# Another order of work for the last four graphs of a pre-norm graph attention layer

## The diff under test

The fetch of g-4 from DRAM goes into the buffer `turned` and no longer into `attn_t`, and the attention of g-4 reads it there. TensorE turns the tiles of g-2 ahead of the attention of g-4, makes the attentions of g-4, g-3 and g-2 in a row, and puts the products with `Wo` of g-4 and g-3 behind them, the latter between the first and the second turned tile of g-1. ScalarE puts three copies of turned tiles between the exponentials of g-1, and the roundings of g-4, g-3 and g-2 behind the exponentials. VectorE's list is reordered to suit.

```diff
+        last_by_squares = graphs - BY_PE - 1
+        def last_squares(graph):
+            return turned[:, (graph - 1) % 2, :, :, :]
...
             def fetch_last(graph):
+                sp.wait_ge(s_aside[(graph - 1) % ASIDE_RING], squares * landed(graph - 1, ASIDE_RING))
                 place = graph % ASIDE_RING
                 sp.wait_ge(s_aside[place], squares * landed(graph, ASIDE_RING))
-                sp.wait_ge(s_av, graph - 1)
-                sp.dma_start(attn_t[:, graph % 2, :, :, :].rearrange("p i h n -> p (i h n)"),
+                sp.dma_start(last_squares(graph).rearrange("p i h n -> p (i h n)"),
                              aside[place]).then_inc(s_fetched_last, DMA)
...
             def attend_tile(graph, ps, t):
+                squares_in = last_squares(graph) if graph == last_by_squares else attn_t[:, graph % 2, :, :, :]
...
                 pe.wait_ge(s_biased, quads * g)
-                pe.wait_ge(s_fetched_last, DMA)
-                attend_to(g - 4, av_bank(g - 4))
                 for t in range(tiles):
                     pe.wait_ge(s_attn, tiles * (g - 2) + t + 1)
                     turn_tile(g - 2, t, t)
+                pe.wait_ge(s_fetched_last, DMA)
+                attend_to(g - 4, av_bank(g - 4))
                 pe.wait_ge(s_last_act, 3)
                 attend_to(g - 3, av_bank(g - 3))
-                pe.wait_ge(s_out, g - 5)
-                product_out(g - 4, o_bank(g - 4))
-                product_out(g - 3, o_bank(g - 3))
 
                 pe.wait_ge(s_last_act, 5)
                 pe.wait_ge(s_last_dve, 1)
                 pe.wait_ge(s_out, g - 4)
                 attend_to(g - 2, av_bank(g - 2))
-                for n, t in enumerate(LAST_TILES):
-                    if n < tiles - 1:
-                        pe.wait_ge(s_last_scaled, n + 1)
-                    else:
-                        pe.wait_ge(s_attn, tiles * (g - 1) + 1)
-                    turn_tile(g - 1, n, t)
+                product_out(g - 4, o_bank(g - 4))
+                pe.wait_ge(s_last_scaled, 1)
+                turn_tile(g - 1, 0, LAST_TILES[0])
+                product_out(g - 3, o_bank(g - 3))
+                pe.wait_ge(s_last_scaled, 2)
+                turn_tile(g - 1, 1, LAST_TILES[1])
+                pe.wait_ge(s_attn, tiles * (g - 1) + 1)
+                turn_tile(g - 1, 2, LAST_TILES[2])
...
             # copy_tile, on ScalarE and on VectorE
-                act.wait_ge(s_av, graph - 1)
+                act.wait_ge(s_av, graph - 1 if graph - 2 != last_by_squares else graph - 3)
...
             # ScalarE
-                exponentials(g - 1, range(8))
+                exponentials(g - 1, range(3))
+                copy_tile(g - 3, 2, 2)
+                exponentials(g - 1, range(3, 9))
+                copy_tile(g - 2, 0, 0)
+                exponentials(g - 1, (9, 10))
+                copy_tile(g - 2, 2, 2)
+                exponentials(g - 1, (11,))
                 round_o(g - 4)
-                copy_tile(g - 3, 2, 2)
-                copy_tile(g - 2, 0, 0)
                 round_o(g - 3)
-                exponentials(g - 1, (8,))
-                copy_tile(g - 2, 2, 2)
-                exponentials(g - 1, (9, 10, 11))
                 round_o(g - 2)
...
             # VectorE
+                copy_tile(g - 2, 1, 1)
                 rest_of_o(g - 4)
-                copy_tile(g - 2, 1, 1)
-                rest_of_o(g - 3)
-                make_out(g - 4)
                 invert(g - 1)
                 factors(g - 1)
                 normalise_last(g - 1, LAST_TILES[0])
+                rest_of_o(g - 3)
                 normalise_last(g - 1, LAST_TILES[1])
+                make_out(g - 4)
+                rest_of_o(g - 2)
                 make_out(g - 3)
-                rest_of_o(g - 2)
                 copy_tile(g - 1, 2, LAST_TILES[2])
```

More of the change, by code:

```diff
@@ L301, in _ @@
                 step(s)
-            fetch_last(graphs - BY_PE - 1)
+            fetch_last(last_by_squares)
             for graph in range(graphs - 7, graphs):
@@ L502, in attend_tile @@
                                             v_rows[:, graph % V_RING, c:c + head],
-                                            attn_t[:, graph % 2, :, t * quads + j, :],
+                                            squares_in[:, :, t * quads + j, :],
                                             start=True, stop=True)
@@ L914, in copy_tile @@
                 dve.wait_ge(s_last_t, (BY_PE - (graphs - graph)) * tiles + n + 1)
-                dve.wait_ge(s_av, graph - 1)
+                dve.wait_ge(s_av, graph - 1 if graph - 2 != last_by_squares else graph - 3)
                 nc.vector.tensor_copy(attn_tile(graph, t), squares_of(last_bank(TILE_BANKS[graphs - graph][n]))
```

## The program it belongs to

```python
h = relu(layernorm(x))
q, k, v = h @ Wq.T, h @ Wk.T, h @ Wv.T + bv            # 12 heads
a = einsum('bnhd,bmhd->bhnm', q, k) * 384**-0.5 + adj[:, None]
a = softmax(where(all(a == 0, -1), -inf, a)); a = nan_to_num(a)
out = x + einsum('bhnm,bmhd->bnhd', a, v) @ Wo.T + bo
```

## The kernel as it stood

| | |
|---|---|
| time, median of three runs | 1115.52 us (1113.96 to 1116.38) |
| profiled execution: time, span | 1114.65 us, 1112.8 us |
| busy: TensorE, VectorE, ScalarE, GpSimd | 98%, 95%, 80%, 74% |
| stretch 1094 to 1098 us: TensorE, VectorE, ScalarE busy | 2.11, 1.49, 1.93 of 4 us |
| stretch 1098 to 1102 us: the same | 4.00, 1.98, 2.78 of 4 us |
| granted TensorE clock in both stretches | 1.00 |

### Profiler output for the unedited kernel

How to read it: one execution, slowest core, us unless ns; L and a number is a source line. 1 busy time by engine, 2 the same in 40 slices (tenths; PEclk the granted TensorE clock), 3 DMA queues, 4 the chain that set the end, 5 groups by cost and what they waited for, 6 DMA issues and landing times.

```text
span 1112.8 us, 37846 instructions
## 1 busy us (share of the span) xinstructions
PE 1089.6 (98%) x12324; PEld 1023.4 (92%) x12324; DVE 1055.8 (95%) x4235; ACT 886.4 (80%) x3858; POOL 826.5 (74%) x1159
## 2 busy tenths in 40 slices
PE   6799999999999999999999999999999999999997
PEld 5789999999999999999999999999999999999996
DVE  5899999999999999999999999999999999999986
ACT  4888888887887887888788788788888878878875
POOL 5677777877877877877877777777778778778753
DMA  6377787787787777777877877877877877877763
GB/s 189 108 233 236 231 266 233 233 269 224 242 263 221 253 252 228 257 248 226 261 240 231 264 230 234 264 232 232 269 226 237 264 228 244 261 229 241 238 200 132
DMA packets 147379, 260.56 MB, mean 234 GB/s; under 512 B 16240, under 2 KB 131184, under 8 KB 147184
## 3 DMA queue, kind: packets, MB, share of 16 engines
q1 hardware_dynamic: 129328, 160.62, 45.0%
q10 hardware_dynamic: 17856, 97.53, 28.5%
HBM read 134.61 MB, written 123.47 MB: 232 GB/s over the span
## 4 chain that ended last, share of the span: by engine, by line
PE 93%; ACT 3%; DVE 2%; issue 1%; POOL 1%; DMA 0%; ACTq 0%; POOLq 0%
PE ps_turn L440 70%; PE ps_scores L491 10%; PE ps_turn L501 8%; PE ps_turn L453 5%; ACT probs L703 2%; DVE scores L861 1%; ACT qk_t L676 0%; POOL h_rows L329 0%; PE ps_scores L532 0%; DMA x_in<-in_x 0%; PE ps_turn L609 0%; PE ps_scores L453 0%; PE ps_scores L440 0%; POOL rstd L322 0%; DVE probs L923 0%
## 5 line engine op out<-in xcount | busy, mean ns | idle before, releaser
L703 ACT ACTIVATE probs<-scores,minus_max 128x128 f32<-128x128 f32 x1536 | 597.8, 394 | 108.0 <-DVE minus_max L861 108.0
L345 POOL TENSOR_TENSOR probs<-probs,factor 128x512 f32<-128x512 f32 x381 | 385.9, 1041 | 263.0 <-DVE factor L894 263.0
L861 DVE CUSTOM_DVE_ANT_0 scores<-ps_scores,adj_in 128x128 f32<-128x128 f32 x1536 | 334.5, 286 | 3.5 <-PE ps_scores L491 2.9
L703 ACT ACTIVATION_READ_ACCUMULATOR probs<-scores,minus_max 128x1 f32 x1536 | 295.1, 192 | 0.0
L879 DVE STREAM_TRANSPOSE turned<-probs 128x1536 f32<-128x1536 f32 x125 | 221.8, 1774 | 0.4 <-POOL probs L345 0.4
L870 DVE TENSOR_REDUCE max_abs<-scores 128x12 f32<-128x1536 f32 x128 | 221.7, 1732 | 0.0
L440 PE MATMUL ps_turn<-h_hi,w_k_hi 128*128 128x256 f32 x576 | 167.5, 291 | 4.8 <-DVE h_lo L848 3.2
L440 PE MATMUL ps_turn<-h_hi,w_q_hi 128*128 128x256 f32 x576 | 167.2, 290 | 4.7 <-DVE h_lo L848 4.7
L440 PE MATMUL ps_turn<-h_hi,w_q_lo 128*128 128x256 f32 x576 | 162.5, 282 | 0.0
L440 PE MATMUL ps_turn<-h_lo,w_q_hi 128*128 128x256 f32 x576 | 162.3, 282 | 0.0
L440 PE MATMUL ps_turn<-h_lo,w_k_hi 128*128 128x256 f32 x576 | 161.8, 281 | 0.0
(11 more groups left out here) (84 smaller groups left out, 2370.0 us busy)
## 6 DMA issues: line engine op xcount, KB each, us to landing
aside<-turned SPq DMA_DIRECT2D x500, 192.0 KB, 4.9
attn_t<-aside ACTq DMA_DIRECT2D x124, 768.0 KB, 5.8
x_in<-in_x SPq DMA_DIRECT2D x128, 192.0 KB, 6.5
out_rows_dram<-out_rows SPq DMA_DIRECT2D x128, 192.0 KB, 4.3
adj_in<-in_adj SPq DMA_DIRECT2D x128, 64.0 KB, 5.2
attn_t<-aside SPq DMA_DIRECT2D x1, 768.0 KB, 5.4
w_q<-in_L_gnn_Wq SPq DMA_DIRECT2D x1, 576.0 KB, 5.3
w_k<-in_L_gnn_Wk SPq DMA_DIRECT2D x1, 576.0 KB, 6.5
```

Source lines behind the costliest of these rows:

```text
L345: nc.gpsimd.tensor_tensor(probs[:, b, of, :], probs[:, b, of, :], factor[:, b, of].unsqueeze(2).to_broadcast([128, quads, nodes]), ALU.mul ...
L703: last = nc.scalar.activation(probs[:, b, h, :], scores[:, b, h // quads, h % quads, :], ACT.Exp, scale=-1.0, bias=minus_max[:, b, h // qu ...
L861: last = nc.vector.tensor_tensor_reduce(out=scores[:, graph % 2, t, j, :], in0=ps_scores[j][:, t * nodes:(t + 1) * nodes], in1=adj_in[:, p ...
```

## Timing with the edit

The kernel needs nearly the same time, 0.17% less.

The changed kernel takes 1113.78 us (median of 22 runs, 1112.92 to 1114.44); before, in runs beside it, 1115.53 us (22 runs, 1113.96 to 1117.53). The ratio is 0.9983, 95% interval [0.9976, 0.9989]: clearly faster, by 1.75 us between the medians and by under 0.2%. The profiled execution took 1114.1 us, its span is 1112.3 us.

A forecast was written before the change was run, and what follows sets the result against it. Inputs, not work, bound TensorE's last 20 us. From squares at 1095.9, attentions, gap, products and turned tiles reach about 1103.5 instead of 1105.3, the rest as before: 1.5 to 2 us off, 1113.7 us, between 1112.4 and 1115.1.

The forecast's parts named there:

- the fetch starts no earlier: Last fetch of g-4's squares: released by their write to DRAM, not the dropped attention wait; TensorE gets them at about 1095.9.
- ScalarE's part: ScalarE at the end: twelve exponentials at 0.39 and three copies at about 0.48 without pause, ending near 1097.7 instead of 1101.5.
- The 1.46 us that the twelve transposes of g-2 were to take off TensorE's path: TensorE's hole ahead of the fetched squares: the twelve transposes move into it, taking 1.46 us off its path.
- The prediction's sum: TensorE from 1095.9: three attentions to 1098.4, gap about 0.5, product to 1100.5, turned tiles and product to about 1103.5, before 1105.3.
- the squares as the last thing that TensorE waits for ahead of the attention of g-4: TensorE ahead of g-4's attention: transpose inputs normalised by then, about one tile a microsecond; squares arrive at about 1095.9.
- The gap of about 0.5 us ahead of the product of g-4: TensorE after three attentions, at 1098.4: waits about 0.5 until g-4 is rounded and its remainder made.
- The feared case: VectorE's end: squares 2 us later delay rounding, last inversion and normalisation behind them; about 1117.8 us; chance of slower 0.05.
- nothing before 1090 us changes: Kernel ahead of its end: nothing before 1090 changes; the expected 1.5 to 2 us comes off the end.

## Afterwards

### Why the prediction was right in time and direction, and which of its steps missed

**The main cause.** In the old order TensorE, and through a rounding also ScalarE, stood still until the fetched squares of g-4 (its turned 32 by 32 blocks, back from DRAM) had landed. In the new order both have other work in that time: over the end of the kernel, from the attention of g-5 to VectorE's last output, TensorE's idle time fell from 3.12 to 1.32 us. What shows it: with the fetch left out the old kernel fell from 1115.20 to 1113.89 us (ratio 0.9988 [0.9979, 0.9996]), while the changed kernel did not get faster (1114.20 us without the fetch, 1113.78 with it; its end in the trace 19.94 and 19.92 us). The change took 1115.53 to 1113.78 us, ratio 0.9983 [0.9976, 0.9989]; its end in the trace fell by 1.92 us counted from the attention of g-5 and by 1.46 counted from that of g-6 (TensorE's wait between the two, for the squares of g-5, was 0.87 us in this execution and 0.42 before).

**Time and direction held.** 1113.7 us was forecast, between 1112.4 and 1115.1, with a gain of 1.5 to 2 us, under 0.2%; it was 1113.78. Two points on the way were near as well: from the attention of g-5, the product of g-4 was forecast at 10.8 us and started at 10.66, the first attention tile of g-1 at 15.4 and 15.31.

**That the fetch starts no earlier held.** It still waits for the write of its own squares to DRAM, 7.3 us in the changed kernel's queue, and was issued 3.65 us after the attention of g-6 before and 3.67 after. The wait on an attention that the change drops had been over 2.7 us before the fetch was issued.

**ScalarE's part held.** Twelve exponentials and three copies without a pause were put at 6.1 us; they ran from 1092.94 to 1099.0. The copies of g-2 could go between them because the fetched squares of g-4 no longer lie in the buffer (`attn_t`) that these copies write, and because TensorE had turned the tiles by then. With ScalarE's old list put back in the changed kernel the time was 1116.68 us, 1.5 us slower than before: ScalarE waited 2.16 us for the attention of g-4 while four exponentials stood behind, and TensorE waited 2.6 us for its copies. The Trainium skill says in "Perfetto Trace Analysis", section "Tensor Engine Instruction (MATMUL, LD_WEIGHTS)", that the queues of ScalarE, VectorE and GpSimd are strictly first in, first out; the trace agrees, with those 2.16 us.

**The 1.46 us that the twelve transposes of g-2 were to take off TensorE's path held in size, by the medians.** They moved into the hole, and the attention of g-3 behind them started 8.59 us after the attention of g-5 instead of 10.07 (10.33 instead of 11.35 from that of g-6). With the transposes put back behind the attention of g-4 the time was 1115.27 us against 1115.20 for the kernel before, so that their place ahead of it is worth about 1.5 us by the medians; the trace of one execution of that kernel, with a fetch of 4.5 us instead of 5.4, shows 0.64.

**But the gain does not lie where the transposes left.** The product of g-4 starts 10.86 us after the attention of g-5 before and 10.66 after (12.14 and 12.40 from the attention of g-6), so hardly earlier if at all: the attention of g-2 is made ahead of it now, and the product waits for ScalarE, as the rounding of g-4 stands behind all exponentials. The prediction's sum has both. The gain shows behind that start, where the stretch to the first attention tile of g-1 fell from 6.36 to 4.65 us. It has two parts:

- The attention of g-2 is done by then, in time that TensorE would else spend waiting. With the products of g-4 and g-3 put back ahead of it, TensorE waited 1.36 us for the remainder of g-4 instead of 0.49, and the stretch was 5.55 us instead of 4.65: 0.90 us. The time of that kernel was 1114.89 us against 1115.40 before, ratio 0.9995 [0.9986, 1.0004].
- The normalised tiles of the last graph are there when TensorE comes to turn them. The stretch was 6.36 us in the old kernel, with or without the fetch, and 5.55 us in the changed kernel with the products put back: 0.81 us. Of it, 0.57 us is TensorE's wait for the second normalised tile, still there without the fetch (0.58). No run separates this part from the rest of the change.

**The step that missed: the squares as the last thing that TensorE waits for ahead of the attention of g-4.** The inputs of the transposes were to be normalised by then. Instead TensorE waited 0.28 and 0.34 us for GpSimd's normalised tiles of g-2 and came to that attention at 1097.37, about half a microsecond after the fetch had landed (1091.39 plus 5.4 is 1096.8). It cost nothing here: the attention ended at 1098.23, and ScalarE, which rounds its result, was busy with exponentials until 1098.99.

**The gap of about 0.5 us ahead of the product of g-4 held**: 0.49 us. The feared case, squares that land 2 us later and push the rounding, the last inversion and the normalisation behind them, was not tried by making them late. Nor was the old kernel run with the transposes alone moved into the hole. That nothing before 1090 us changes fits the diff, but no run tests it: the two traces lie 1.39 us apart there.

### What to carry to other kernels

Where two in-order engines wait for one late transfer, move work into both holes and let the copies follow on the second engine: here TensorE's new order, with the transposes in its hole, was worth nothing while ScalarE's list still had a rounding ahead of ready exponentials. Do not look for the gain only where work left; look at the next instruction that everything meets at (here the first product of g-4, which hardly moved) and at how much work is already done when it starts (from there to the first attention tile of g-1 6.36 us fell to 4.65). A transfer's price is found quickly by leaving it out: 1.3 us by the medians in the old order, none in the new. When the ends of two executions are compared, count from more than one instruction: here the gain was 1.92 us from one start and 1.46 from the one before, since a wait between them differed.

### What the runs showed that was not expected

The same normalisation of a 128x512 tile on VectorE took 0.69, 1.06 or 1.53 us. In the kernel before, the two stand back to back, 2.14 us together, and by this view of L923 they differ:

```profile
L923 DVE TENSOR_TENSOR probs<-probs,factor x2: 691/1109/1527, 1102.1 to 1102.7; 128x512 f32<-128x512 f32 x2
```

GpSimd normalised its own tile beside them, from 1102.12 to 1103.66 us (1.54 us, against 1.04 for each of its three ahead), and VectorE's second ended at 1104.2, some 0.55 us after it. In the changed kernel a remainder stands between VectorE's two and the second took 1.06 us, ending at 1102.58, again 0.54 us after GpSimd's (1102.04). The Trainium skill says in "SBUF — State Buffer", section "SBUF: two separate sides", that of a VectorE operation with two SBUF inputs and a GpSimd operation that reads SBUF the one that starts first holds the shared port pair for its whole instruction, and the other waits; these times agree. The remainder between VectorE's two reads PSUM beside SBUF and took its usual 0.55 us while GpSimd ran. From 1100.44 to 1102.58 the three took 2.14 us, as long as the two alone before: the remainder ran in time that VectorE would have spent waiting.

The spread of the times shrank too: 1114.01 to 1117.98 us for the kernel before (35 runs), 1113.65 to 1114.28 with its fetch left out (11 runs), 1112.92 to 1114.44 for the changed kernel (22 runs). That the fetch makes the spread is not shown: with the transposes put back, where TensorE waits for the fetch again, eleven runs lay within 1 us.
